# Terms and weights of a three-stage convolution kernel in another order, and the spatial convolution of two blocks in two pieces

## The diff under test

- Block 3: the rounding of the second weights and the scales (`weight_integers(1)`, `bn_weight_scales`) go behind both gates in VectorE's list; the transposes of the second weights go from behind step 3 to behind step 5.
- `low_term` of groups 0 and 1 (one half before, the other behind `chan_diag`) goes wholly behind the next block's `chan_diag`; for group 2 both halves go to block 4, behind the statistics.
- y = out + x of group 2 goes from GpSimd to VectorE; the remainder stays on GpSimd.
- ScalarE makes both mid terms ahead of the spatial gate.
- SyncE issues two copies of q of group 0 ahead of y of group 2 and two behind it; before, y came first.
- Blocks 4 and 5: `spatial_conv` is done in two pieces of six products, behind step 1 and step 2, each followed by one 128x512 product of zeros; in block 4 `chan_gate` goes behind step 2.

```diff
-        def y_by_pool(g, h):
+        def y_by_pool(g):
-            return g < LAST
+            return g < LAST - 1
+        def rest_by_pool(g):
+            return g < LAST
...
+            copies_of_y(0)
+            copies_of_y(1)
+            copies_of_q(0, (0, 2))
+            copies_of_y(2)
+            copies_of_q(0, (1, 3))
+            copies_of_y(LAST)
+            copies_of_q(1, (0, 2, 1, 3))
+            copies_of_q(2, (0, 2, 1, 3))
...
                 if y is not None:
                     high_term(y, 1)
+                    mid_term(y, 0)
                 if p is not None:
                     chan_hidden(p)
                 if y is not None:
-                    mid_term(y, 0)
+                    mid_term(y, 1)
                 if q is not None:
                     spatial_gate(q)
                 if p is not None:
                     chan_gate(p)
-                if y is not None:
-                    mid_term(y, 1)
...
             def first_weight_matrices():
-                dve.wait_ge(wturn_mm, 3)
+                dve.wait_ge(wturn_mm, 2)
...
                 if p is not None:
                     chan_diag(p)
-                if 0 <= t - 3 < LAST:
-                    low_term(t - 3, 1)
+                if 0 <= t - 3 < LAST - 1:
+                    for h in range(2):
+                        low_term(t - 3, h)
...
                 if t == 3:
-                    weight_integers(1)
-                    bn_weight_scales()
                     weight_terms()
                 if p is not None:
                     chan_pick(p)
...
                     spatial_gate(q)
                 if p is not None:
                     chan_gate(p)
+                if t == 3:
+                    weight_integers(1)
+                    bn_weight_scales()
                 if q is not None:
                     for h in range(2):
                         apply_gates(q, h)
-                        if not y_by_pool(q, h):
+                        if not y_by_pool(q):
                             add_x(nc.vector, dve, q, h)
+                        if not rest_by_pool(q):
                             rest_of_y(nc.vector, dve, q, h)
                             low_term(q, h)
...
-                if q is not None and q < LAST:
-                    low_term(q, 0)
+                if q == LAST - 1:
+                    for h in range(2):
+                        low_term(q, h)
...
-            def spatial_conv(g):
-
-                pe.wait_ge(stats_ok, 2 * (g + 1))
...
+            def spatial_conv(g, pieces):
+
+                if 0 in pieces:
+                    pe.wait_ge(stats_ok, 2 * (g + 1))
...
-                for i, (e, ch) in enumerate(terms):
+                for i in range(3 * pieces[0], 3 * pieces[-1] + 3):
+                    e, ch = terms[i]
...
-                mm.then_inc(sconv_mm, 1)
+                if 1 in pieces:
+                    mm.then_inc(sconv_mm, 1)
...
-            def keep_warm(products):
+            def keep_warm(products, bank=0):
                 for _ in range(products):
-                    nc.tensor.matmul(turn_ps[0][:, :], idle[:, 0:P], idle[:, :], start=True, stop=True)
+                    nc.tensor.matmul(turn_ps[bank][:, :], idle[:, 0:P], idle[:, :], start=True, stop=True)
...
-                        after[(2, 3, 3)[i]].append((turn_weights, i))
+                        after[(2, 3, 5)[i]].append((turn_weights, i))
...
+                if q is not None and t < G:
+                    after[1].append((spatial_conv, q, (0, 1)))
+                elif q is not None:
+                    for piece in range(2):
+                        after[1 + piece].append((spatial_conv, q, (piece,)))
+                        after[1 + piece].append((keep_warm, 1, 1))
                 if q is not None:
-                    after[1].append((spatial_conv, q))
                     for h in range(2):
                         after[3].append((spread_gates, q, h))
                 if p is not None:
-                    after[2 if q is None else 1].append((chan_gate, p))
+                    after[2 if q is None or t >= G else 1].append((chan_gate, p))
```

More of the change, by code:

```diff
@@ L274, in images @@
             return J * g0, J * (g1 - g0)
-        def y_by_pool(g, h):
+        def y_by_pool(g):
+            return g < LAST - 1
+        def rest_by_pool(g):
             return g < LAST
         def y_done(g, h):
-            if y_by_pool(g, h):
+            if y_by_pool(g):
                 return y_pool_ok, 2 * g + h + 1
-            return y_ok, h + 1
+            return y_ok, 2 * (g - LAST + 1) + h + 1
         def rest_done(g, h):
-            if y_by_pool(g, h):
+            if rest_by_pool(g):
                 return rest_pool_ok, 2 * g + h + 1
@@ L362, in _ @@
                 sp.dma_start(w_raw[:, i, :], w_all).then_inc(w_in, 16)
[L364 to L373, removed]
-                        for j in (0, 2, 1, 3):
[L375 to L392, removed]
@@ new lines, in copies_of_y @@
+            def copies_of_y(g):
+                if g == 0:
+                    sp.wait_ge(border_ok, 6)
+                for h in range(2):
+                    for done in (high_ok, mid_ok, low_ok):
+                        sp.wait_ge(done, 2 * g + h + 1)
+                    if g == LAST:
+                        for j in (0, 2, 1, 3):
+                            copy_of_y(sp, g, j, h).then_inc((yrep_in[g], yrep_low_in)[h], 16)
+                if g < LAST:
+                    for j in (0, 2, 1, 3):
+                        copy_of_y(sp, g, j).then_inc(yrep_in[g], 16)
@@ new lines, in copies_of_q @@
+            def copies_of_q(g, images):
+                sp.wait_ge(q_ok, 2 * (g + 1))
+                for j in images:
+                    copy_of_q(sp, g, j).then_inc(qrep_in[g], 16)
+            copies_of_y(0)
[6 more added lines that the diff above has]
+            copies_of_q(2, (0, 2, 1, 3))
+            sp.wait_ge(conv_mm, set_no(AT[2, LAST - QSLOTS], 1) + 1)
@@ L393, in _ @@
+            for h in range(2):
+                sp.wait_ge(q_ok, 2 * LAST + h + 1)
+                for j in ((0, 2, 1, 3), (0, 2))[h]:
+                    copy_of_q(sp, LAST, j, h).then_inc(qrep_in[LAST], 16)
             for n in range(RESULTS):
@@ L455, in _ @@
                     for h in range(2):
-                        if y_by_pool(q, h):
+                        if y_by_pool(q):
                             add_x(nc.gpsimd, pool, q, h)
                     for h in range(2):
-                        if y_by_pool(q, h):
+                        if rest_by_pool(q):
                             rest_of_y(nc.gpsimd, pool, q, h)
@@ L802, in second_weight_matrices @@
                 full, high, low = w2_full[rows, :, :], w2_term[rows, 0, :, :], w2_term[rows, 1, :, :]
+                dve.wait_ge(wturn_mm, 3)
                 nc.vector.tensor_scalar(full.rearrange("p a o -> p (a o)"), route_ps[rows, WTURN0 + TAPS * C:WTURN0 + (TAPS + 3) * C],
@@ L970, in turn_weights @@
                 if i == 0:
+                    pe.wait_ge(wint_ok, 1)
+                    pe.wait_ge(cz_ok, 3)
+                if i == 2:
                     pe.wait_ge(wint_ok, 2)
-                    pe.wait_ge(cz_ok, 3)
+                    pe.wait_ge(w1_ok, 1)
                 for n in (range(0, 4), range(4, TAPS), range(TAPS, TAPS + 3))[i]:
@@ L998, in conv_step @@
                     if t == G:
-                        pe.wait_ge(w1_ok, 1)
                         pe.wait_ge(border_ok, 6)
@@ L1061, in turn_pixels @@
                 mm.then_inc(turn_mm, 1)
-            def spatial_conv(g):
-                pe.wait_ge(stats_ok, 2 * (g + 1))
[L1066 to L1069, removed]
+            def spatial_conv(g, pieces):
+                if 0 in pieces:
+                    pe.wait_ge(stats_ok, 2 * (g + 1))
+                    if g == 0:
+                        pe.wait_ge(band_ok, 1)
+                    else:
+                        pe.wait_ge(sexp_ok, g)
                 terms = [(e, ch) for e in (0, -1, 1) for ch in range(2)]
-                for i, (e, ch) in enumerate(terms):
+                for i in range(3 * pieces[0], 3 * pieces[-1] + 3):
+                    e, ch = terms[i]
                     k0, k1 = max(0, -e), min(CHUNKS, CHUNKS - e)
```

## The program it belongs to

```python
# x: (16, 32, 32, 32), f32. Stage 0: routed convolution with gates
p = mean(x, axis=(2, 3))
h = relu(bn(p @ rw1.T)); g = sigmoid(bn(h @ rw2.T))
rweights = softmax(g @ rw3.T + rb3)                    # 16 experts, per image
w = einsum('be,eoihw->boihw', rweights, experts)
out = conv3x3_per_image(x, w)                          # 32 -> 32 channels
cw = sigmoid(bn(relu(bn(mean(out) @ ca_w1.T)) @ ca_w2.T))
out = out * cw                                         # channel gate
sp = concat([mean over channels, max over channels])
sw = sigmoid(bn(conv7x7(sp, sa_w)))                    # "spatial convolution"
y = out * sw + x                                       # spatial gate, input added
# Stages 1 and 2: quantised 3x3 convolutions, 32 -> 32 channels
wq = clip(round(w / s), -127, 127) * s
q = pact(bn(conv3x3(y, wq1)), a1)                      # rounds to 255 levels
q = pact(bn(conv3x3(q, wq2)), a2)
result = pact(requant(q, s3) + requant(y, s3), a3)
```

## The kernel as it stood

| | before |
|---|---|
| median of 3 runs (lowest, highest) | 109.63 us (109.17, 111.38) |
| profiled execution, its own time / span | 109.27 / 107.5 us |
| mean granted TensorE clock | 0.89 |
| busy: PE, DVE, ACT, POOL | 91.8, 67.5, 53.0, 42.6 us |
| chain that ended last: PE, DVE, SyncE issuing (SPq), DMA | 42%, 25%, 15%, 11% |

### Profiler output for the unedited kernel

One profiled execution on the slowest core, in us unless ns is written; L12 is line 12 of the kernel. 1 busy time (PEld: TensorE's weight loads), 2 busy tenths in 40 slices (PEclk: granted clock), 3 DMA queues, 4 the chain that ended last, 5 costly groups with the idle time before them and its releaser, 6 DMA issues.

```text
span 107.5 us, 2405 instructions
## 1 busy us (share of the span) xinstructions
PE 91.8 (85%) x929; PEld 44.6 (42%) x929; DVE 67.5 (63%) x172; ACT 53.0 (49%) x100; POOL 42.6 (40%) x56
## 2 busy tenths in 40 slices
PE   5988999999999999689999499996769999992800
PEld 2234722247342744072834356563334554441500
DVE  3387892158039987997339764698996132387380
ACT  4589950250262264447223374454346253696690
POOL 8386001019999609950098202994144000000000
PEclk9999755999999999997559975999995899999995
DMA  3899999999410000000840007402987698688345
GB/s 99 240 379 411 213 228 227 232 233 227 117 48 3 6 0 0 3 0 6 205 126 0 0 0 182 154 3 50 273 259 223 157 239 245 205 231 289 144 186 204
DMA packets 8659, 16.26 MB, mean 151 GB/s; under 512 B 968, under 2 KB 3144, under 8 KB 8648
## 3 DMA queue, kind: packets, MB, share of 16 engines
q1 hardware_dynamic: 8424, 15.90, 52.7%
q10 hardware_dynamic: 224, 0.21, 0.7%
HBM read 7.12 MB, written 2.10 MB: 86 GB/s over the span
## 4 chain that ended last, share of the span: by engine, by line
PE 42%; DVE 25%; SPq 15%; DMA 11%; issue 3%; ACT 1%; DVEq 0%
PE conv_ps L1028 17%; DVE stats L719 9%; SPq L326 8%; DMA qrep<-qpad 7%; SPq L335 7%; PE gate_ps L1089 5%; DMA params_sb<-in_params 4%; DVE ypad L790 3%; PE gate_ps L964 3%; PE turn_ps L1060 3%; PE conv_ps L1023 3%; PE turn_ps L1074 3%; PE turn_ps L1096 2%; PE conv_ps L1017 2%; DVE rep L844 2%
## 5 line engine op out<-in xcount | busy, mean ns | idle before, releaser
L1028 PE MATMUL conv_ps<-rep,mixed 96*32 96x512 f32 x192 | 27.5, 692 | 0.0
L1023 PE MATMUL conv_ps<-rep,w_mat 96*32 96x512 bf16 x288 | 19.9, 423 | 1.6 <-DMA rep<-ypad 1.6
L532 ACT ACTIVATE level<-conv_ps,bn_bias,bn_scale 128x512 uint8<-128x512 f32 (+1 forms) x17 | 12.5, 747 | 9.7 <-PE conv_ps L1023 5.7
L449 POOL COPY rep<-x 32x1024 f32<-32x1024 f32 (+1 forms) x12 | 12.5, 1041 | 7.0 <-DVE route_mat L682 6.3
L310 POOL TENSOR_TENSOR x<-conv,x 128x512 f32<-128x512 f32 x6 | 7.5, 1275 | 16.2 <-DVE conv L735 16.2
L719 DVE TENSOR_REDUCE stats<-turn_ps 128x16 f32<-128x512 f32 x16 | 9.9, 683 | 4.9 <-PE turn_ps L1060 4.9
L1023 PEld LDWEIGHTS conv_ps<-rep,w_mat 96*32 96x32 bf16 x288 | 8.3, 103 | 11.0 <-issue 3.7
L1017 PE MATMUL conv_ps<-qrep,w_term 96*32 96x512 f16 (+1 forms) x216 | 11.0, 355 | 2.2 <-DMA qrep<-qpad 2.2
L465 POOL TENSOR_SCALAR x<-x,out_ninv 128x512 f32<-128x512 f32 x8 | 9.1, 1140 | 6.2 <-DVE conv L315 5.5
L1096 PE MATMUL turn_ps<-qrep 128*128 128x512 f16 x29 | 10.1, 483 | 1.2 <-DVE qrep L617 1.2
L551 ACT ACTIVATE ypad<-x 128x512 bf16<-128x512 bf16 x8 | 5.1, 632 | 10.4 <-POOL x L310 6.0
(11 more groups left out here) (123 smaller groups left out, 122.0 us busy)
## 6 DMA issues: line engine op xcount, KB each, us to landing
rep<-ypad SPq DMA_DIRECT2D x12, 216.8 KB, 3.3
qrep<-qpad SPq DMA_DIRECT2D x12, 203.6 KB, 3.6
x<-in_x SPq DMA_DIRECT2D x4, 512.0 KB, 7.4
rep<-in_x_rep SPq DMA_DIRECT2D x2, 918.0 KB, 16.2
out<-conv SPq DMA_DIRECT2D x7, 256.0 KB, 2.8
rep<-in_x_rep SPq DMA_DIRECT2D x2, 816.0 KB, 19.2
rep<-ypad SPq DMA_DIRECT2D x8, 108.4 KB, 2.9
ex<-in_experts SPq DMA_DIRECT2D x1, 576.0 KB, 6.2
```

The lines of the kernel that those rows point to most:

```text
L449: nc.gpsimd.tensor_copy(*shifted_copy(LAST, k, j)).then_inc(xcopy_pool_ok, 1)
L532: nc.scalar.activation(level[:, b, px], ps[:, px], ACT.Relu, scale=bn_scale[:, kind - 1:kind], bias=bn_bias[:, kind - 1:kind]).then_inc(co ...
L1023: mm = nc.tensor.matmul(conv_ps[n % 3][C * j:C * (j + 1), :], w1_mat[0:COPIES, 3 * a + k, :], rows, start=(a == 0 and k == 0), stop=(a == ...
L1028: mm = nc.tensor.matmul(conv_ps[n % 3][C * j:C * (j + 1), :], mixed[0:COPIES, g, a, j, :], rows, start=(a == 0), stop=(a == 2))
```

## A guess before measuring

From 44 to 72 us TensorE's and VectorE's lists, releasing each other, were taken to bound the kernel. 1.4 + 0.6 + 2.5 + 1.0 - 0.5 - 1.0 = 4.0 us, less about 0.7 for SyncE's issues: 3.3 us, 106.3 us; range 104.0 to 109.0.

## On the chip

Change in run time: -3.4%.

| | before | changed |
|---|---|---|
| median (lowest, highest) of 6 runs each | 109.4 us (108.75, 112.19) | 107.7 us (105.18, 109.03) |
| ratio, changed to before | | 0.9658, 95% interval 0.958 to 0.9736 |
| profiled execution, its own time / span | 109.27 / 107.5 us | 108.97 / 107.0 us |
| mean granted TensorE clock | 0.89 | 0.912 |
| busy: PE, DVE, ACT, POOL | 91.8, 67.5, 53.0, 42.6 us | 90.0, 67.7, 53.5, 40.3 us |

The ratio takes only the executions within 1.5% of their kernel's fastest, four of six before and two of six changed, while the medians take all and stand 1.6% apart; the profiled execution of the changed kernel is one of its longer ones.

What follows compares the result with a forecast made beforehand.

Steps and rivals of the forecast that it cites:

- the clock of block 3 stays up: Block 3: with the gap gone, the clock was expected to stay high, giving back about 2.5 us, 0.88 for the transposes.
- the gap ahead of block 3 itself: Block 3: moving the low terms out of the way of `chan_diag` was to save about 1.4 us.
- 0.6 us less gap in block 4: Block 4: TensorE stands 1.36 us; taking the low term from ahead of `chan_diag` was to save 0.6 us.
- 1 us of clock there: Block 4: it may give another 1 us, beside the 0.6 us of shorter gap.
- 1 us for the split: Blocks 4 and 5: split spatial convolution ends later, so `spread_gates` starts about 1 us later; the sum subtracts 1.0.
- 0.5 us on the path for y of group 2 on VectorE: The sum y of group 2 puts about 1.4 us on VectorE, some 0.5 of it on the path.
- 0.7 us at the end for y of group 2 issued two copies later: After the copies start, the path is SyncE's issues; y of group 2 two copies later costs about 0.7 us.
- 4.0 us gained at the start of the copies: Sum at the copies' start: 1.4 + 0.6 + 2.5 + 1.0 - 0.5 - 1.0 = 4.0 us.
- The other side: Clock still falls in block 3 or before blocks 5 and 6; split's 1 us per block eats the rest: 110.0 us.

## Review

### Why the prediction was mostly right

The prediction was 106.3 us with a range of 104 to 109, from 109.63 us: 3.0% less. Measured were 107.7 us against 109.4, 1.6% less by the medians, with a ratio of 0.9658 (95% interval 0.958 to 0.974) as the result takes it. In a second set on another chip the medians were 107.0 against 112.0 us, 4.4% less.

**Main cause.** The gain comes from block 3 (from its `chan_hidden` product to that of block 4), where VectorE no longer has low terms and the second weights' rounding ahead of the items that TensorE waits for. Among the small products of the block TensorE then has no wait over 0.31 us, the granted clock stays at 1.00, and the block takes 11.47 us instead of 14.59. With the order of terms and weights alone, nothing else of the change, the kernel took 106.2 us against 112.0 on the same chip and block 3 the same 11.47 us. In the four profiles with both parts of the order, block 3 took 11.46 to 11.47 us three times and 13.64 once; in the four that lacked one part or both it took 14.59 to 15.91.

What makes the clock fall is shown less firmly. In the fourth of the profiles with both parts it fell in block 3 without a wait ahead of it, and in block 2 of the kernel with the order alone TensorE waited 1.42 us for the gates and the clock stayed up (the eight transposes behind the wait took 1.09 us). The wait's length alone does not decide it. The mid terms, on ScalarE, moved together with the low terms in every run, so their own share is not known.

**The forecast said that without the gap ahead of `chan_hidden` the clock of block 3 stays up, worth 2.5 us. The size was about right (3.1 us, of which 0.2 are the shorter gap at its end), the reason was incomplete.** It put this on the low terms alone. With the terms moved alone, the gap fell from 1.4 to 0.30 us, but VectorE still rounded the second weights ahead of `chan_pick`, TensorE waited 0.87 us for that, the clock fell, and block 3 took 15.15 us; the kernel took 108.3 against 111.0 us. With the weights moved alone the gap of 1.40 us stayed and nothing was gained (111.25 against 110.97 us; ratio 1.008, interval 0.999 to 1.017). Only both together took both waits away. The prediction hardly read what the move of the weights did: that was the step it skipped.

**It counted 1.4 us for the gap ahead of block 3 itself: about 1.0 measured.** From `chan_hidden` of block 2 to that of block 3, the kernel with the terms moved took 11.28 us and that with the weights moved 12.31.

**It counted 0.6 us less gap in block 4, and 1 us of clock there: missed.** The gap was 1.36 us before and is 1.12 to 1.14 us in three of four profiles with the new order. The low term (0.60 us) left the path, but the second weights' three operations, still ahead of `chan_diag`, took 1.55 us in the changed kernel instead of 0.91. The fourth profile, where they took 0.75 us, had a gap of 0.19. In the first profile of the change the clock fell in block 4 again (transposes of gates 1.97 us); in a second one it did not. The block as a whole took 12.03 and 10.72 us, against 10.02 before: a loss where 1.6 us of gain were forecast.

**It counted 1 us for the split and named 1 us in each of two blocks: right in block 4, wrong in block 5.** The sum subtracts the delay once, though the text has it twice. In block 4 the gates came 1.16 us later with the split (4.49 against 3.33 us, both at the high clock). In block 5 the way from the spatial convolution to the gates grew only from 3.97 to 4.17 us, and it took 4.24 us with the order alone, which has no split: before, VectorE had a low term ahead of this gate, and in the changed kernel that is done earlier. What the pieces may save is that the clock stays up in block 4: it did in two of three profiled kernels that had them, against one of five without. At the end none of this could be measured: 107.0 us with the split and 106.1 without, 114.8 with the split alone against 112.0 without, both with overlapping ranges. Whether the split costs or is neutral stays open; it is not where the gain comes from.

**It counted 0.5 us on the path for y of group 2 on VectorE: undersized.** At the high clock the statistics began 1.90 us after the first pixel transpose instead of 0.70 us, so 1.2 us later, and TensorE waited 1.2 us for them.

**It counted 0.7 us at the end for y of group 2 issued two copies later: undersized, 2.3 us for y itself.** The prediction took it that y's terms and the casts of q would be ready together, at the time of before. In the changed kernel the terms of y of group 2 were complete at 71.08 us, 2.2 us sooner than before; but SyncE first waited for the casts of q (71.89 us) and issued two copies of them, and y followed at 73.36 us, where it had been issued at 73.38 before the change. TensorE's wait for these copies ahead of block 6 grew from 1.64 to 2.66 us. Not all of it reaches the end. In a second profile of the changed kernel the chain that ended last runs through this wait (terms complete at 70.54 us, copies issued from 72.68 us). In the first it runs past it, through the last terms of y of group 3 at 80.45 us.

**Luck.** The forecast was 4.0 us gained at the start of the copies. The two profiles of the changed kernel show 1.5 and 2.1 us (first issue at 71.92 and 71.24 us against 73.38). The first of them also ran its last convolution at the low clock, which took 4.35 us instead of 2.79, and ended only 0.5 us sooner. That the forecast total of 3.3 us lies near the measured change (1.7 us by the medians, 3.7 by the ratio) is earned for the main term, block 3, and luck for the rest, where several terms were missed in both directions.

**The other side was 110.0 us: the clock still falls in block 3 or at the waits before blocks 5 and 6, and the split's delay eats the rest. The first happened once, and was not enough.** In a second profile of the changed kernel the clock fell in block 3 (13.64 us) although there was no gap, and the kernel still took 108.2 us in that execution.

### What to carry to other kernels

Where two engines release each other in order, look at everything that stands in the slower list ahead of each item that the other waits for, and move it all: taking one wait away only brings TensorE to the next, and here either half of the move left the clock down in block 3. A short wait on TensorE is to be priced by what the granted clock does behind it, too: before the change a wait of 1.4 us and the small products behind it were followed by about 7 us at the low clock, and the block took 3.1 us longer than without. But such a fall is likely behind a wait, not certain, so one profile does not settle it. The split and its filler products had a price at the items behind them and brought no gain here that could be measured.

### What the runs showed of the hardware

The clock's fall differs between executions of one program. The changed kernel had it in blocks 2 and 4 and at the last convolution in one profile, and in blocks 2 and 3 in the next. Nearly the same wait ahead of block 4, 1.14 and 1.12 us, was followed by the low clock in the kernel with the order alone and by the high clock in the changed kernel without its split. The first 20 us differ in the same way: `chan_hidden` of block 1 came at 27.57 us in the profile of before and at 24.5 to 25.7 us in the seven others, whose program is the same up to there. The Trainium skill, page "TensorE: Matmul & The Clock Gate", Part 1 ("The HAM clock gate"), says that the number of matmuls that run slow at the start of a kernel varies between runs of the same kernel; these traces show such differences in mid-kernel.

Small operations of VectorE took longer where GpSimd was at work. The cast of the second weights took 0.59 us in the kernel with the order alone, while GpSimd worked without a break, and 0.21 us in the second profile of the changed kernel, where GpSimd stood idle. Two roundings of the second weights took 0.71 and 0.68 us beside GpSimd's work, with the terms moved alone, and 0.34 and 0.30 us in the changed kernel, where GpSimd was idle. That the one slows the other is argued from these pairs; no run moved GpSimd's work alone.

A start that is sooner by 3 us is partly lost again. Where the start was fast, VectorE reached the weights' rounding before the weights had landed, in six of the seven profiles with a wait of 1.2 to 2.7 us; in the profile of before, with its slow start, it did not wait.
